# Weight splits placed around the barrier between two stages, and one group's slots made earlier

**Profiler page.** The page is one execution under the profiler, slowest core; times in us unless marked ns, Lnnn a source line. Parts: engine busy times, 40 slices in busy tenths (PEclk is TensorE's granted clock), DMA queues, the critical chain, the costliest instruction groups (busy, mean ns, idle before and its releaser), DMA issues. The chain is left out here.

```text
span 1465.0 us, 30800 instructions
## 1 busy us (share of the span) xinstructions
PE 1208.3 (82%) x8700; PEld 1012.8 (69%) x8701; DVE 1018.7 (70%) x2367; ACT 464.6 (32%) x1197; POOL 685.6 (47%) x530
## 2 busy tenths in 40 slices
PE   6998988988989898841740278999999999999995
PEld 5776767776757676631430267988888898898895
DVE  4117959999999999996855367666666666666663
ACT  2011222323332132312031344444444444444442
POOL 1000221766666566755466324454554544455454
PEclk9998999998989899875765679999999999999998
DMA  9994553665656463629321524544444444444442
GB/s 321 398 322 127 140 164 90 174 172 159 176 164 170 115 179 96 162 76 268 103 60 51 132 33 52 66 59 61 65 57 62 59 60 61 58 65 57 62 60 28
DMA packets 215171, 175.31 MB, mean 120 GB/s; under 512 B 121864, under 2 KB 198694, under 8 KB 215104
## 3 DMA queue, kind: packets, MB, share of 16 engines
q1 hardware_dynamic: 170128, 115.36, 32.0%
q0 software_dynamic: 34720, 34.38, 14.5%
q10 hardware_dynamic: 10256, 24.73, 4.6%
HBM read 69.24 MB, written 88.47 MB: 108 GB/s over the span
## 5 line engine op out<-in xcount | busy, mean ns | idle before, releaser
L1233 POOL DMA_INDIRECT out<-yb,meta x182 | 297.6, 1635 | 339.6 <-DMA out<-yb,meta 200.8
L1017 PE MATMUL bankK<-normedT,conv_w 128*128 128x333 f32 x864 | 277.5, 470 | 0.0
L128 POOL DMA_INDIRECT expert_inputs<-slot_rows,slots x176 | 231.8, 1317 | 85.3 <-issue 59.9
L1306 DVE TENSOR_TENSOR hidden<-silu,bankU 128x256 f32<-128x256 f32 x364 | 153.1, 421 | 154.0 <-PE bankU L1346 98.5
L1262 ACT ACTIVATE silu<-bankG 128x256 f32<-128x256 f32 x364 | 139.2, 384 | 306.6 <-PE bankG L1346 306.6
L1017 PEld LDWEIGHTS bankK<-normedT,conv_w 128*128 128x128 f32 x864 | 169.1, 202 | 77.7 <-issue 12.2
L1359 PE MATMUL bankY<-expert_weights,hidden_high 128*128 x728 | 179.8, 247 | 0.8
L1360 PE MATMUL bankY<-expert_weights,hidden_high 128*128 x728 | 179.8, 247 | 0.0
L1361 PE MATMUL bankY<-expert_weights,hidden_low 128*128 x728 | 179.6, 247 | 0.0
L709 DVE TENSOR_TENSOR prod<-window_values,kb 128x960 f32<-128x960 f32 (+1 forms) x135 | 167.9, 1253 | 3.6
L727 DVE TENSOR_TENSOR hidden_group<-hidden_group,prod 128x960 f32<-128x960 f32 (+1 forms) x135 | 169.0, 1252 | 0.5
(11 more groups left out here) (162 smaller groups left out, 2304.2 us busy)
## 6 DMA issues: line engine op xcount, KB each, us to landing
patches<-in_x SPq DMA_DIRECT2D x16, 1536.0 KB, 8.6
expert_inputs<-prod ACTq DMA_DIRECT2D x6, 3430.0 KB, 23.5
token_rows<-rowbuf SPq DMA_DIRECT2D x32, 492.0 KB
window_values<-token_rows SPq DMA_DIRECT2D x32, 264.0 KB, 5.5
hidden_group<-token_rows SPq DMA_DIRECT2D x32, 264.0 KB, 7.0
window_values<-token_rows SPq DMA_DIRECT2D x32, 192.0 KB, 5.7
kb<-token_rows SPq DMA_DIRECT2D x32, 148.5 KB, 4.7
token_rows<-rowbuf SPq DMA_DIRECT2D x32, 148.0 KB
```

The costliest lines, as they stand in the source:

```text
L128: nc.gpsimd.indirect_dma_start(out=xslots[:, :], out_offset=bass.IndirectOffsetOnAxis(ap=idx[g % 2][:, k, r:r + 1], axis=0), in_=xrow[g % ...
L1017: mm = T_.matmul(bankK[(u + t) % 2][:, 0:L], conv_w[:, t // 2, k, :], qT[u][:, t, k:k + L], start=(k == 0), stop=(k == K - 1))
L1233: nc.gpsimd.indirect_dma_start(out=out[:, :], out_offset=bass.IndirectOffsetOnAxis(ap=meta[t % NMETA][:, c, 0:1], axis=0), in_=yb[v][:, c, ...
L1306: V.tensor_tensor(hf[j % 2][:, :], sg[j % 2][:, :], bankU[j][:, 0:TS], ALU.mult)\
```

**Timings so far.**

- median of 3 runs: 1472.23 us (1465.93 to 1474.36)
- profiled execution, its own time: 1466.77 us
- span of that execution: 1465.0 us
- TensorE busy (matmul): 1208.3 us, 82%
- VectorE busy: 1018.7 us, 70%
- GpSimd busy: 685.6 us, 47%
- ScalarE busy: 464.6 us, 32%
- chain that ended last, by engine: PE 38%, issue 3%, DVE 1%, DMA 1%, POOL 1%

**Task.**

```python
h = _L0_tok_ref(x, W, b)
h = jnp.concatenate([h, txt], axis=1)                  # 32 x 333 x 192
h = h + attn(_layernorm(h), ...)                       # 9-tap window, softmax weights per head
xf = _layernorm(h).reshape(-1, D)
scores, idx = jax.lax.top_k(xf @ Wg, 2)
weights = jax.nn.softmax(scores, axis=-1)
...
h1 = jnp.einsum('ecd,edh->ech', xg, W1)                # per expert, at most `capacity` tokens
act = h1[..., :H] * silu(h1[..., H:])
ye = jnp.einsum('ech,ehd->ecd', act, W2)
out = out.at[buf.reshape(-1)].add((w_buf[..., None] * ye).reshape(E * capacity, D), mode='drop')
```

**Patch.** The splits of experts 1 to 3 are made before the barrier, those of experts 4 to 7 behind it and before the first tile; the first tile waits for all of them, and no tile holds a split. The raw weights lie two slots further instead of one, and the last two experts have a staging tile each; the patches, and two temporary tiles of the last group, change their place in memory for that. A high part waits for one low part fewer. For the next to last group, the slots are made behind tap 4 of the last group's window instead of behind tap 6, and its 22 row scatters are issued as 15 and 7 instead of 7 and 15.

```diff
+EARLY = 4
         def split_high(act, e, raw):
-            wait(act, w_low, e)
+            wait(act, w_low, e - 1)
             nc.scalar.mul(w_all[:, e, 0, :], raw, WSCALE).then_inc(w_high, 1)
...
+            xb = [in_slab(f"patches{u}", [128, 2, KC * TI]) for u in range(2)]
             wp_sb = in_slab("wp_sb", [128, KC, D])
...
-            xb = [in_slab(f"patches{u}", [128, 2, KC * TI]) for u in range(2)]
...
-            prodL = [w_all[:, E - 1, u, 0:2 * SLICES[0][1] * D].bitcast(fp32) for u in range(2)]
+            prodL = [w_all[:, 1, u, 0:2 * SLICES[0][1] * D].bitcast(fp32) for u in range(2)]
...
-            SC_AT = (0, 7, TOPK * R)
+            SC_AT, SC_END = (0, 7, TOPK * R), (0, 15, TOPK * R)
...
                 for e in range(1, E - 2):
-                    load_w(sp, e, raw_at(e + 1), w_loaded[1])
+                    load_w(sp, e, raw_at(e + 2), w_loaded[1])
...
-                scatter(NG - 2, 0)
+                scatter(NG - 2, 0, SC_END)
                 slice_norm(NG - 1, 0)
                 slice_norm(NG - 1, 1)
                 low_parts(NG - 1, 0)
-                scatter(NG - 2, 1)
+                scatter(NG - 2, 1, SC_END)
...
                 split_high(act, 0, raw0)
+                act.wait_ge(w_loaded[1], 64 * (E - 3))
+                for e in range(1, EARLY):
+                    split_high(act, e, raw_at(e + 2))
...
-                    if k == 6:
+                    if k == 4:
                         offsets(h)
                         places(h)
...
                 split_low(dve, 0, raw0)
+                for e in range(1, EARLY):
+                    split_low(dve, e, raw_at(e + 2))
...
-            wstage = sb("wstage", [128, WROW])
+            wstage = [sb(f"wstage{n}", [128, WROW]) for n in range(2)]
...
-            AHEAD = 2
...
-                return wstage[:, :] if e == E - 1 else raw_at(e + 1)
+                return wstage[e - E + 2][:, :] if e >= E - 2 else raw_at(e + 2)
...
-                act.wait_ge(w_loaded[1], 64 * (E - 3))
-                for e in range(1, AHEAD):
+                for e in range(EARLY, E):
+                    if e == E - 2:
+                        act.wait_ge(w_loaded[2], 128)
                     split_high(act, e, raw_of(e))
...
-                        if first_body(i) and t + AHEAD < E:
-                            if t + AHEAD == E - 2:
-                                act.wait_ge(w_loaded[2], 128)
-                            split_high(act, t + AHEAD, raw_of(t + AHEAD))
...
-                for e in range(1, AHEAD):
+                for e in range(EARLY, E):
                     split_low(dve, e, raw_of(e))
...
-                        if first_body(i) and t + AHEAD < E:
-                            split_low(dve, t + AHEAD, raw_of(t + AHEAD))
...
-                    if first_body(i):
-                        pe.wait_ge(w_low, t + 1)
+                    if first_body(i) and t == 0:
+                        pe.wait_ge(w_low, E)
```

More of the change, by code:

```diff
@@ L429, in low_parts, with scatter @@
                         .then_inc(xl_ready, 1)
-                def scatter(g, half):
+                def scatter(g, half, at=SC_AT):
                     if half == 0:
@@ L437, in scatter @@
                         settled(pool)
-                    for n in range(SC_AT[half], SC_AT[half + 1]):
+                    for n in range(at[half], at[half + 1]):
                         scatter_rows(g, n, scattered)
```

**After the run.** The kernel now needs 1.0% less time.

The changed kernel takes 1456.24 us (median of 4 runs, 1454.38 to 1457.46), the kernel before 1471.97 us (4 runs, 1465.93 to 1474.36). The ratio is 0.9898, with a 95% interval of 0.9878 to 0.9919: 15.7 us less.

A forecast was written before the change was run, and what follows sets the result against it. Behind the barrier TensorE was taken to bound the kernel, except in the first tiles, which wait for VectorE's low parts. Removed splits -25 us, barrier unmoved, +5 us behind it: -20 us, so 1452 us, 8 in 10 between 1445 and 1462 us.

The forecast's parts named there:

- Six tiles without splits, -25 us: First six tiles behind the barrier: without splits and pauses, 63.3 us fall to 38.1 us, about 25 us less.
- TensorE bounds the work behind: Behind the first six tiles TensorE is the limit, so nothing there can win back or lose the 25 us.
- The barrier stays: Ahead of the first tile: three low parts may hold GpSimd 7 us, earlier slots return about that; barrier unmoved.
- The step that failed: Ahead of the barrier: slots made two taps earlier give back about 7 us, as GpSimd had idled waiting for them.
- Behind the barrier, +5 us: Between barrier and first tile: four low parts instead of one, three more held scatters, all eight experts awaited; 5 us added.
- three held scatters of 2.3 us: Behind the barrier: three more scatters held by low parts, 2.3 us each, counted within the 5 us added.
- The way to the other side: Late last loads and scatters held on both sides of the barrier start the first tile 28 us later: 1475 us; slower 0.03.

The follow-up runs named there:

- 17 rows ahead: Changed kernel with all splits ahead of the barrier, low parts in eight instructions, 17 last-group rows ahead, 5 behind: 1439.57 us, 0.9778 to before.

**Why the prediction was right in its sum and wrong in two of its terms.**

The kernel became 15.7 us faster (1456.24 us against 1471.97 us) because the weight splits left the first six tiles of the second stage, where they made TensorE wait. Those six tiles fell from 63.3 to 37.2 us, and about 10 us of that were given back ahead of the first tile. The forecast was 1452 us, 20 us faster. A split makes an expert's high part on ScalarE and its low part on VectorE; a scatter is one indirect DMA by which GpSimd sends rows to the experts' slots.

**Six tiles without splits, -25 us: right.** The profiles give -26.2 us. That TensorE bounds the work behind, so that nothing there wins or loses, held as well: from the first gate of tile 6 to the end both profiles have 573.9 us. With the splits moved and the rest left as before, the kernel took 1454.85 us, so this part is the whole gain. The prediction said that each tile waits until VectorE has made the next expert's low part. The trace before has that wait at one remove: TensorE waited five times, 17.3 us in all, for ScalarE's gate, and the gate stood behind a high part which had waited for VectorE's low part. ScalarE's and TensorE's lines of the kernel before, for tile 1:

```profile
837.24 2.55 ACT L111 ACTIVATE expert_weights<-expert_weights 128x2816 f16<-128x2816 f32 x1 [3.49 <-DVE expert_weights L115]
```

```profile
840.20 0.29 PE L1342 MATMUL bankG<-xeT,expert_weights 128*128 128x256 f16 x1 [5.23 <-ACT silu L1262]
```

**"The barrier stays": wrong, it came 6.0 us later.** The prediction saw that a low part on VectorE holds GpSimd's scatters and put that at up to 7 us for the three low parts ahead of the barrier. That was right: four held scatters cost 8.0 us where one had cost 1.7 us. The step that failed is that the slots made two taps earlier, with their rows sent as 15 and 7, give as much back. They give nothing. Put alone into the kernel before, that part of the change gave a ratio of 0.9992 (0.9979 to 1.0005). The next to last group's scatters start earlier, but 15 of them now stand ahead of GpSimd's normalisation of the last group. That starts late, the last group's slots come about 5 us later, and its scatters begin 86.8 us behind the last softmax, against 87.2 us before. The hold has a part in this too: six of the 15 scatters ran beside taps of the window on VectorE and took 1.91 to 2.14 us instead of 0.97 us, some 6 us in all. By an estimate from these rows, the 15 would otherwise have ended about when the normalisation could start; no run tried it. Removing the low parts' holds, by low parts in instructions of 352 columns, brought the barrier back to 0.8 us from its old place.

**Behind the barrier, +5 us: too much, it was 3.7 us.** The prediction did not work this term out: its own three held scatters of 2.3 us make 6.9 us. Three scatters were held there instead of the four counted, since the last two experts' weights land late, and they cost 4.0 us more than the one held there before.

**The way to the other side, 28 us of later start: half of its mechanism was real, its size a third.** The first gate came 9.7 us later against the last softmax, by held scatters on both sides of the barrier. Late loads were named too, but the first tile did not wait for them: TensorE's first matmul started 5.2 us behind the end of the last scatter (842.99 against 837.79 us), much as before the change (826.52 against 820.98 us, 5.5 us), and the last low parts had ended at 839.94 us. The late loads reached the first tile only through that last scatter, which their low parts held for 2.3 us. The loads are the second limit: with low parts in 352 columns, and so with the holds gone, the scatters ended at 823.6 us, the last low parts only at 833.5 us, and TensorE started right behind those.

The forecast of 5 us for all that is added was the mis-sized term; with 9.7 us the sum would have been 1457 us. That it came as near as 4.2 us is in part luck: of the 6.0 us missed at the barrier, 1.2 us came back in the six tiles and 1.3 us behind the barrier.

What holds a scatter was settled by runs that changed only the low parts' instructions. Beside an instruction of 512 columns with both inputs in SBUF a scatter took 1.23 to 1.50 us; beside the same instruction with one input in PSUM it took 0.97 us, as with VectorE idle. With 2816 columns it took 2.70 us, with 352 columns 1.00 us. So a scatter that meets a VectorE instruction with two SBUF inputs is held until about its end: in the kernel before, the scatter that started at 807.45 us ended at 810.76 us, 0.85 us behind the low part beside it. The Trainium skill has this rule in "SBUF — State Buffer", section "Who interferes with whom": a DVE instruction with two SBUF inputs contends with a GpSimd instruction that reads SBUF, and one with at most one SBUF input, outside the 2-port modes, does not contend. The runs here agree (1.23 to 1.50 us against 0.97 us). That the scatter is a reader because it fetches its row numbers from SBUF was not tried.

How much of the 26.2 us is TensorE's clock? TensorE's activity from the first gate of tile 0 to that of tile 6, first before the change, then after it: length, busy times, granted clock as a share of full speed, DMA share, GB/s.

```profile
827.80:891.13 63.33, 46.04 (x362) 37.44 (x361) 39.07 (x78) 29.13 (x54) 12.46 (x8) 0.85 0.26 39
```

```profile
844.27:881.42 37.15, 37.15 (x362) 33.94 (x361) 23.46 (x74) 16.84 (x48) 13.15 (x8) 0.97 0.45 64
```

Both have 362 matmul records. They took 46.04 us before and 37.15 us after, so by the profiles 17.3 us of the gain are pauses that are gone, and 8.9 us are the same matmuls running faster. The forecast named only the pauses, though its 25 us, taken from settled tiles, holds both. The first mean of the clock lies between the two levels, 1.2 and 2.4 GHz: with a pause in each tile TensorE ran part of the matmuls at the lower one. Without pauses it ran nearly the whole stretch at the higher one. That the pauses caused the lower clock stays open, since no run kept the waits and changed the clock.

**What to carry to other kernels.**

Work that sits in the first turns of a loop whose engine is the limit is worth moving ahead of it, but its price is what it does to the engines that are the limit there: price it by the other engine's rows that run beside it, not by its own length. Where GpSimd issues indirect DMAs, cut long VectorE instructions with two SBUF inputs into short ones, or give one of the inputs from PSUM if another engine has the time: cutting the low parts into eight took 8.4 us off this kernel, though VectorE worked longer. And an earlier start of one transfer is worth only what the queue behind it does with it: here 15 rows sent early, six of them held by the window's taps, stood in the way of the next group, and the gain came to zero.

**What the runs showed of the hardware.**

- The barrier between the stages comes 5.30 us behind the end of GpSimd's last scatter, in the kernel before, the changed one and most others, but only 1.0 us behind VectorE's last instruction where that sets it (low parts in 352 columns, and 17 rows ahead). By these two numbers VectorE may work some 4.3 us longer than GpSimd at no cost.
- The hold is not a sharing of a rate. In an unbroken row of low parts of 3.0 us each, GpSimd does one scatter per low part. In a row of low parts of 0.44 us per instruction it does a scatter every 1.30 us, against 1.28 us with VectorE idle.
- The hold is not one of the low parts alone. VectorE's taps of the window, also with two inputs from SBUF and 1.15 to 1.35 us long, held six of the 15 scatters sent early in the changed kernel to 1.91 to 2.14 us, against 0.97 us.
